# A mixture-of-experts stage on one core: two dense groups instead of three, six sorted into 56 tiles, three rotating return buffers

**Profiler page.** One profiled execution on the slowest core, in us unless ns is written; L12 is line 12 of the kernel. 1 busy time (PEld: TensorE's weight loads), 2 busy tenths in 40 slices (PEclk: granted clock), 3 DMA queues, 4 the chain that ended last, 5 costly groups with the idle time before them and its releaser, 6 DMA issues.

```text
span 1523.6 us, 38875 instructions
## 1 busy us (share of the span) xinstructions
PE 1419.2 (93%) x14805; PEld 1097.5 (72%) x14805; DVE 920.5 (60%) x2386; ACT 837.5 (55%) x1622; POOL 660.8 (43%) x678
## 2 busy tenths in 40 slices
PE   6999999996999999999699998899999999998997
PEld 5776767675777876887466666678888888885864
DVE  3334444434789975434679998775666767656223
ACT  4545554443777875545267776555555556542531
POOL 3244444334234652006677876532234444433034
PEclk9999999998999999999789999999999999999999
DMA  5020320000357632237000000000000000001323
GB/s 160 17 64 8 100 92 28 8 5 1 142 203 274 229 130 72 78 118 274 19 12 2 2 2 2 14 2 6 7 6 8 11 11 7 9 11 41 103 69 87
DMA packets 97824, 92.65 MB, mean 61 GB/s; under 512 B 21869, under 2 KB 71658, under 8 KB 97386
## 3 DMA queue, kind: packets, MB, share of 16 engines
q1 hardware_dynamic: 93034, 80.71, 16.3%
q0 software_dynamic: 4608, 9.45, 2.0%
HBM read 31.92 MB, written 58.21 MB: 59 GB/s over the span
## 4 chain that ended last, share of the span: by engine, by line
PE 57%; issue 14%; POOL 13%; DVE 8%; ACT 4%; DMA 2%; SPq 1%; POOLq 0%; DVEq 0%; ACTq 0%
PE bank L3137 6%; PE bank L3103 6%; PE bank L3097 4%; PE bank L3116 4%; PE bank L1538 4%; POOL s_p L1217 4%; PE bank L1554 4%; PE bank L3128 3%; PE bank L854 2%; PE bank L2505 2%; PE bank L2515 2%; PE bank L874 2%; POOL s_level L467 2%; PE bank L827 2%; POOL s_rows L3564 2%
## 5 line engine op out<-in xcount | busy, mean ns | idle before, releaser
L2887 POOL TENSOR_TENSOR s_p<-s_p,s_inverse 128x616 f32<-128x616 f32 x64 | 78.3, 1229 | 221.5 <-DVE s_inverse L3024 221.5
L1324 ACT COPY s_pT<-bank 77x512 f32<-77x512 f32 (+1 forms) x256 | 135.1, 584 | 71.0 <-PE bank L1538 70.7
L1538 PE MATMUL bank<-ident,s_p 128*77 128x128 f32 (+1 forms) x1024 | 142.2, 287 | 17.0 <-ACT s_p L1315 10.3
L1538 PEld LDWEIGHTS bank<-ident,s_p 128*77 128x77 f32 (+1 forms) x1024 | 117.8, 149 | 45.7 <-ACT s_p L1315 28.9
L1217 POOL TENSOR_TENSOR s_p<-s_p,s_peak 128x1024 f32<-128x1024 f32 x64 | 120.2, 1898 | 33.9 <-DVE s_peak L1408 33.9
L1315 ACT ACTIVATE s_p<-s_p 128x616 f32<-128x616 f32 (+1 forms) x128 | 111.2, 889 | 32.2 <-POOL s_p L1217 27.7
L720 DVE TENSOR_TENSOR s_aT<-bank,s_weight 128x512 f32<-128x512 f32 x64 | 44.3, 692 | 98.8 <-PE bank L864 82.3
L3008 DVE TENSOR_REDUCE s_peak<-bank 128x8 f32<-128x616 f32 x64 | 50.7, 792 | 79.3 <-PE bank L3116 79.3
L2944 ACT ACTIVATE s_p<-s_p 128x616 f32<-128x616 f32 x64 | 46.5, 727 | 82.0 <-DVE s_p L3012 81.9
L1394 DVE TENSOR_TENSOR s_p<-bank,pos_bias 128x1024 f32<-128x1024 f32 x64 | 77.6, 1217 | 21.4 <-PE bank L1527 21.4
L3103 PE MATMUL bank<-pos_bias,s_ctx 128*32 128x128 f32 x3072 | 90.5, 274 | 0.0
(11 more groups left out here) (363 smaller groups left out, 3543.3 us busy)
## 6 DMA issues: line engine op xcount, KB each, us to landing
sorted_tokens<-s_zero SPq DMA_DIRECT2D x4, 5632.0 KB, 19.6
sorted_tokens<-s_zero SPq DMA_DIRECT2D x8, 2560.0 KB, 16.3
routed_tokens<-s_routed SPq DMA_DIRECT2D x24, 256.0 KB, 2.4
s_tokens<-sorted_tokens SPq DMA_DIRECT2D x48, 64.0 KB, 1.8
s_rows<-sorted_tokens SPq DMA_DIRECT2D x48, 64.0 KB, 1.8
x_all<-x SPq DMA_DIRECT2D x8, 256.0 KB, 3.1
w_s_gateup<-s_gateup SPq DMA_DIRECT2D x1, 2048.0 KB
out<-x_all SPq DMA_DIRECT2D x8, 256.0 KB, 2.6
```

Source lines behind the costliest of these rows:

```text
L1324: nc.scalar.copy(pT[0:keys, b % 2, 4 * q:4 * q + 4, :].rearrange("m h t -> m (h t)"), bank[0:keys, flip_bank("p", b, q), :]).then_inc(drai ...
L1538: last = nc.tensor.transpose(bank[0:keys, into, j * T:(j + 1) * T], p[:, b % 2, 4 * q + j, :], core.ident[:, :])
L2887: nc.gpsimd.tensor_tensor(part, part, inverse[:, b % 2, heads].unsqueeze(2).to_broadcast([P, HU, M]), ALU.mult).then_inc(share_ready, 1)
```

**Timings so far.**

| what | before |
|---|---|
| measured time, median of 3 | 1561.71 us (1556.27 to 1563.02) |
| profiled execution: span from first to last instruction | 1523.6 us |
| mean granted TensorE clock | 0.980 |
| PE busy | 1419.2 us (93%) |
| PEld busy | 1097.5 us (72%) |
| DVE busy | 920.5 us (60%) |
| ACT busy | 837.5 us (55%) |
| POOL busy | 660.8 us (43%) |
| chain that ended last | PE 57%, issue 14%, POOL 13%, DVE 8%, ACT 4% |

**Task.**

```python
t = x * jax.lax.rsqrt(jnp.mean(x * x, axis=-1, keepdims=True) + RMS_EPS) * norm_weight
tokens = t.reshape(-1, D)                     # 4096 x 128
gate_scores, expert_idx = jax.lax.top_k(tokens @ gate_w.T, 2)
routing_weights = jax.nn.softmax(gate_scores, axis=-1)
combine = jnp.zeros((T, E)).at[jnp.arange(T)[:, None], expert_idx].add(routing_weights)
def body(acc, params):                        # for each of the eight experts
    W1, B1, W2, B2, c = params                # 128 -> 256 -> 128
    h = jax.nn.gelu(tokens @ W1.T + B1, approximate=False)
    return (acc + c[:, None] * (h @ W2.T + B2), None)
out, _ = jax.lax.scan(body, jnp.zeros_like(tokens), (w1, b1, w2, b2, combine.T))
return x + out
```

**Patch.** DENSE goes from 3 to 2, so 16 dense units and 14 quads (56 tiles) are computed, and the sorted regions grow from 2,560 to 3,072 rows per expert. The last part of stage 3 has eight units instead of sixteen. Results come back in three rotating buffers of a group instead of two; GpSimd starts three gathers per unit instead of two, and three groups are gathered in stage 3 (four before) and the other three (one before) over the first 20 steps of stage 4. VectorE adds two groups in stage 3 (four before) and the others in stage 4. The routing steps of a group in stage 2 start two to four steps earlier, and the dispatch is spread to one batch per step. The last group's moments move into stage 2. Constants of the tile tables get room for 56 tiles. The diff, cut to its core:

```diff
@@ -1634,7 +1634,7 @@
                 if cross:
                     for g in range(1, GROUPS):
                         load_ctx(sp, g)
-                        if following and g >= 2:
+                        if following:
                             following.by_sync(sp, g)
...
@@ -1681,24 +1681,26 @@
     w.s3_count = w.load("s3", "w_s3_count", [P, E3], a["count"][0:E3].unsqueeze(0).to_broadcast([P, E3]))
 
 
-DENSE = 3
+DENSE = 2
 SORTED = GROUPS - DENSE
 TILES3 = SORTED * G * 2 + E3
 QUADS3 = TILES3 // G
+MOST_TILES = max(TILES3, TILES6)
 REGION3 = SORTED * GT
 CLEARINGS3 = 4
-CLEARINGS_AT = {2: (0, 1), 3: (2, 3), 4: (4,), 5: (5,), 6: (6,), 7: (7,)}
+CLEARINGS_AT = {1: (0,), 2: (1, 2), 3: (3,), 4: (4,), 5: (5,), 6: (6,), 7: (7,)}
 FLIGHTS = 4
 TOKENS = SORTED + 1
 UNITS3 = DENSE * E3
 AHEAD_OF_TILES = E3
-RETURNED = 4
-OPEN3 = {"norm": 17, "flip": 19, "keys": 20, "queries": 21, "scores": 23}
+RETURNED, IN_TURN, RETURNS = 3, 3, 3
+ADDED = 2
+OPEN3 = {"norm": 9, "flip": 11, "keys": 12, "queries": 13, "scores": 15}
 DENSE_FIRST = GROUPS - DENSE
-STARTS3 = {1: 1, 2: 9}
+STARTS3 = {1: 1}
 ORDER3 = [g for g in range(DENSE, GROUPS)] + [g for g in range(DENSE)]
 COUNTED, SETTLED = 1, 3
-AHEAD = {G * m + 8: m for m in range(GROUPS - 2)}
+AHEAD = {G * m + 7: m for m in range(GROUPS - 2)}
 SENT = range(DENSE, GROUPS)
 
 
@@ -1707,11 +1709,11 @@
     return {G * (g - DENSE) + phase: g for g in SENT}
 
 
-ROUTED_AT = [[(name, sent_at(phase)[step]) for phase, name in ((16, "ahead or combine"), (12, "xnT"), (13, "logits"))
+ROUTED_AT = [[(name, sent_at(phase)[step]) for phase, name in ((12, "ahead or combine"), (9, "xnT"), (10, "logits"))
               if step in sent_at(phase)] for step in range(BATCH + 1)]
-TOKENS_AT, X_AT, GAP_AT = sent_at(10) | {G * SORTED + 10: 0}, sent_at(12) | {G * SORTED + 12: 0}, sent_at(15)
-CHOSEN_AT, RUNNING_AT, RANKED_AT = sent_at(14), sent_at(15), sent_at(17)
-SENT_AT = {step + k: (g, (2 * k, 2 * k + 1)) for step, g in sent_at(18).items() for k in range(2) if step + k < BATCH}
+TOKENS_AT, X_AT, GAP_AT = sent_at(8) | {G * SORTED + 8: 0}, sent_at(10), sent_at(12)
+CHOSEN_AT, RUNNING_AT, RANKED_AT = sent_at(11), sent_at(11), sent_at(13)
+SENT_AT = {step + n: (g, n) for step, g in sent_at(14).items() for n in range(G)}
...
     hT = sbuf("hT", [P, 2, CHUNKS, GT])
     total = sbuf("total", [P, 2, G, D])
     routed = sbuf("routed", [P, 2, G, D])
-    combineT = sbuf("combineT", [E3, GT])
     zero = sbuf("zero", [P, GT])
...
     done_index = sbuf("done_index", [P, SORTED * G, 2], U32)
     counts = sbuf("counts", [P, E3])
     rows = tokens[:, 0:FLIGHTS, :, :].rearrange("p f n d -> p (f n) d")
+    returned = tokens[:, 0:2 * RETURNS, :, :].rearrange("p (j k) n d -> p j k n d", k=2)
     sorted_xnT = rowsT
-    b1_all = b2_all = h = padded = ends = starts = gaps = passed = skipped = owner = owners = owners_index = None
+    combineT = b1_all = b2_all = h = padded = ends = starts = gaps = passed = skipped = owner = owners = owners_index = None
...
     rows_landed = [sem(f"rows_landed{k}") for k in range(FLIGHTS)]
     routed_stored = [sem(f"routed_stored{k}") for k in range(2)]
-    gathered = [sem(f"gathered{k}") for k in range(2)]
+    gathered = [sem(f"gathered{k}") for k in range(RETURNS)]
...
@@ -1996,9 +1998,7 @@
         if piece in AHEAD:
             scales_of(AHEAD[piece])
         if piece in SENT_AT:
-            g, batches = SENT_AT[piece]
-            for n in batches:
-                dispatch(g, n)
+            dispatch(*SENT_AT[piece])
         if piece == "norm":
             scales_of(GROUPS - 2)
             return
@@ -2006,19 +2006,17 @@
             return
         before.memory(pool)
         scales_of(GROUPS - 1)
-        for step, g in sent_at(18).items():
-            for n in range(G):
-                if step + n // 2 >= BATCH:
-                    dispatch(g, n)
+        for step, sent in SENT_AT.items():
+            if step >= BATCH:
+                dispatch(*sent)
         pool.wait_ge(gap_ready, SORTED + 1)
         for used in core.used:
             pool.sem_clear(used)
         pool.sem_inc(core.set_back, 1)
         add_total(0)
         for k in range(FIRST, UNITS3):
-            if k == E3 * 2 + 1:
-                add_total(1)
-            bring_back(pool, DENSE + (k - FIRST) // G, (k - FIRST) % G)
+            for turn in range(IN_TURN):
+                bring_back(pool, IN_TURN * (k - FIRST) + turn)
             if k == OPEN3["norm"]:
                 following.by_gpsimd(pool, "norm")
             if k == OPEN3["keys"]:
...
@@ -2027,28 +2025,28 @@
 
     def gather(pool, step):
 
-        g, n = DENSE + RETURNED + step // G, step % G
-        if g < GROUPS:
-            bring_back(pool, g, n)
-
-    def bring_back(pool, g, n):
-
-        j, b = g - DENSE, (g - DENSE) * G + n
-        if (j, n) == (0, 0):
+        later, steps = (SORTED - RETURNED) * 2 * G, G * GROUPS - 3 * G
+        for turn in range(min(step, steps) * later // steps, min(step + 1, steps) * later // steps):
+            bring_back(pool, RETURNED * 2 * G + turn)
+
+    def bring_back(pool, turn):
+
+        b, k = divmod(turn, 2)
+        j, n = divmod(b, G)
+        if turn == 0:
             pool.wait_ge(done_ready, 1)
-            for k in range(2):
-                pool.wait_ge(routed_stored[k], QUADS3 // 2 * 16)
-        if j >= 2 and n == 0:
-            pool.wait_ge(added, 2 * (j - 1))
-        for k in range(2):
-            nc.gpsimd.indirect_dma_start(
-                out=rows[:, j % 2 * 2 * G + 2 * n + k, :], out_offset=None, in_=done_dram[:, :],
-                in_offset=bass.IndirectOffsetOnAxis(ap=done_index[:, b, k:k + 1], axis=0)).then_inc(gathered[j % 2], 16)
+            for half in range(2):
+                pool.wait_ge(routed_stored[half], QUADS3 // 2 * 16)
+        if j >= RETURNS and (n, k) == (0, 0):
+            pool.wait_ge(added, 2 * (j - RETURNS + 1))
+        nc.gpsimd.indirect_dma_start(
+            out=returned[:, j % RETURNS, k, n, :], out_offset=None, in_=done_dram[:, :],
+            in_offset=bass.IndirectOffsetOnAxis(ap=done_index[:, b, k:k + 1], axis=0)).then_inc(gathered[j % RETURNS], 16)
 
     def add_results(dve, g):
 
         j = g - DENSE
-        dve.wait_ge(gathered[j % 2], (j // 2 + 1) * G * 2 * 16)
+        dve.wait_ge(gathered[j % RETURNS], (j // RETURNS + 1) * G * 2 * 16)
         dve.wait_ge(x_normed, nth(g) + 1)
         for k in range(2):
             if k:
@@ -2056,7 +2054,7 @@
             for n in range(G):
                 x = core.x[:, home(g) * G + n, :]
                 last = nc.vector.scalar_tensor_tensor(
-                    out=x, in0=rows[:, j % 2 * 2 * G + 2 * n + k, :], scalar=share[:, g * G + n, k:k + 1], in1=x,
+                    out=x, in0=returned[:, j % RETURNS, k, n, :], scalar=share[:, g * G + n, k:k + 1], in1=x,
                     op0=ALU.mult, op1=ALU.add)
             last.then_inc(added, 1)
         dve.wait_ge(added, 2 * j + 2)
...
             if k + 1 not in (FIRST, UNITS3):
                 gelu_of(k + 1)
+            if k == 0:
+                normalise_x(0)
             if group_in(k, 1) is not None:
                 normalise(group_in(k, 1))
...
             last.then_inc(out_used, 1)
 
         if piece in range(BATCH + 3):
-            if piece % G == 3 and piece > G:
+            if piece % G == 2 and piece > G:
...
         dve.wait_ge(w.landed["s3"], w.count["s3"])
         dve.wait_ge(w.landed["s6"], w.count["s6"])
         before.memory(dve)
-        moments_of(GROUPS - 1)
         def unit(k):
...
                 following.by_vector(dve, "first")
             unit(k)
-            if (k - FIRST) % G == 1 and k - FIRST > G:
-                add_results(dve, DENSE + (k - FIRST) // G - 1)
+            if (k - FIRST) % IN_TURN == 1 and k - FIRST > IN_TURN:
+                add_results(dve, DENSE + (k - FIRST) // IN_TURN - 1)
             if k == OPEN3["norm"] - 1:
                 core.wait_set_back(dve)
                 following.by_vector(dve, "norm")
-        add_results(dve, DENSE + RETURNED - 1)
 
...
     def x_of(engine, g):
         if g < DENSE:
             engine.wait_ge(x_ready, g + 1)
-        elif g < DENSE + RETURNED:
+        elif g < DENSE + ADDED:
             engine.wait_ge(added, 2 * (g - DENSE + 1))
         else:
...
```

More of the change, by code:

```diff
@@ L2318, in settle @@
             link(nc.vector.tensor_scalar(gaps[:, :], padded[0:1, 1, :], -1.0, float(REGION3), ALU.mult, ALU.add))
-            tile_start = w.tile_start[:, :].unsqueeze(2).to_broadcast([1, TILES3, E3 - 1])
+            tile_start = w.tile_start[:, 0:TILES3].unsqueeze(2).to_broadcast([1, TILES3, E3 - 1])
             link(nc.vector.tensor_tensor(passed[:, :, :],
@@ L2325, in settle @@
             link(nc.vector.tensor_reduce(owner[:, 1, :], skipped[:, :, :], AX.X, ALU.add))
-            link(nc.vector.tensor_tensor(owner[:, 1, :], owner[:, 1, :], w.tile_start[:, :], ALU.add))
```

(30 more changed lines are left out.)

**Effect.** New time over old: 0.9974, so close to no change.

The kernel after takes 1556.84 us (median of 20 runs, 1552.32 to 1562.95), the kernel before 1562.24 us over 20 runs. The ratio is 0.9974 with a 95% interval of 0.9964 to 0.9985: about 4 us faster. (The two medians lie 5.4 us apart; what follows goes by the ratio.) The profiled execution of after took 1553.88 us.

A forecast was written before the change was run, and what follows sets the result against it. TensorE was taken to set the pace in stage 3. Dense units -33.4, quads +9.7, tail +5, stage 4 +8 and stage 2 +3 gave -7.7 us, so 1554 us, range 1540 to 1573.

The forecast's parts named there:

- The shorter tail of stage 3: End of stage 3: eight dense units fewer save 33.4 us; 5 us charged for fitting in gathers and the last total.
- Two quads: Tiles of stage 3: two more quads at 4.86 us each lie on the path and add 9.7 us.
- Additions in stage 4: Stage 4: 24 more VectorE additions are 12 us, some 8 us showing; sixteen gathers moved there, 15 us, mostly hide.
- Stage 2: Stage 2: one more group routed and dispatched, with its steps closer together, costs 3 us, an estimate.
- The way to the other side: Stage 4: GpSimd's gathers delay 20 steps; gathers, additions, tail stall exposed: +14 us, 1576 us; slower by over 0.5%: 0.22.

**Why the prediction was right in direction and wrong in size.**

**What moved the time.** The kernel went from 1562.24 to 1556.84 us, a ratio of 0.9974 or 4 us less, where 7.7 us less was forecast. The change is two changes of opposite sign. The earlier routing schedule of stage 2, put alone into the kernel before, makes it 16 us faster (1543.0 us against 1559.17 us beside it, ratio 0.9896). All the rest, two dense groups instead of three with 56 tiles, more results gathered and added later, then costs 12 us, and the sum is the measured 4 us. The main cause of that cost is stage 4, the attention with position bias: it grew from 208.8 us in the trace with the new schedule alone to 229.9 us, because VectorE now adds the results of four groups there and not of one. Each block of eight additions stands ahead of the work for the next batches and makes its step 11.9 us long. With the additions of stage 4 left out, the stage takes 210.0 us and the kernel 12 us less (1544.46 us, ratio 0.9895). With GpSimd's gathers in stage 4 left out instead, the stage takes 224.6 us and the kernel 3.6 us less, within the uncertainty, and the steps of 11.9 us stay. Why the kernel gained 12 us without the additions where its stage 4 lost 20 is open in part: the interval of the timed saving is 7 to 18 us, and the stretch ahead of stage 4 differed by several us between traces of the same instructions.

**The shorter tail of stage 3: the difference was right, by errors that cancelled.** The prediction priced the eight dense units taken away at 33.4 us (4.2 us each, the length of the tail before shared among its sixteen units) and charged 5 us for the gathers that must fit into the eight units left, a saving of 28.4 us in all. The tail went from 78.3 to 49.0 us, 29.3 us. But the 66.9 us that the price came from were of the execution profiled first (span 1523.6 us), which has none of the long waits of a second trace of before (span 1559.2 us), where the tail is 78.3 us. A unit with nothing beside it takes 3.5 us; the rest of the 4.2 is mostly the opening of stage 4, which the change leaves in place (35.3 us for eight units and the opening, when no gathers run, is 7.3 us more than eight bare units). And the gathers cost more than 5 us: with the gathers of the tail left out it takes 35.3 us instead of 49.0, 13.7 us less, and the kernel 14.5 us less (1542.97 us, ratio 0.9881). They do not do it by filling GpSimd, which is busy for 25.6 of the 49.0 us. Six of them stand ahead of its work on the scales of the next stage, and TensorE waits 3.8 us for that; later VectorE stands still for 8.8 us with no releaser in the profile and TensorE for 7.4 us with it. Both waits are gone without the gathers. How the gathers bring about the second is not shown, nor whether the writes that clear the regions, which keep the DMA engines over 90% busy beside them, take part.

**Two quads: nearly right.** The prediction added 9.7 us for them. The stretch of tiles grew by 11.4 us, with a quad still at 4.8 us.

**Additions in stage 4: the step that failed most.** The prediction said that 24 more additions are 12 us of VectorE and that 8 us of it would show, and that the gathers there would mostly hide. The stage grew by 20 us. A group of four steps with a block of additions takes 32.0 to 32.9 us, one with neither block nor gathers 26.8 us: 5.2 to 6.1 us a block, some 17 us for three more blocks, more than the additions' own time. The gathers there are the smaller part, 5.3 us for the 24 of after, where before had eight. Three things were left out of the term. The eight additions are one block on which the next group's moments, the biased scores and the addition to x of the current batch all wait, so nothing of it hides, however free the engines are over 60 us. Beside GpSimd's work on the scores the block is 4.75 us long, while the same eight additions take 2.32 us where GpSimd only starts gathers. And TensorE, idle for 4.25 us, comes back at a granted clock of 0.57 for the next 4 us. The mean busy shares of VectorE and TensorE that the prediction argued from, 94%, say nothing of that.

The Trainium skill, SBUF — State Buffer, "Who interferes with whom", says that a VectorE instruction with two SBUF inputs contends with a GpSimd instruction that reads SBUF. The trace is in line with it: the additions read two tiles in SBUF, take 347 ns in the median, and the longest takes 1980 ns, about as long as one of GpSimd's operations on the scores (1901 ns), which run beside the block. No run here takes that GpSimd work away from the additions.

**Stage 2: the wrong sign.** The prediction charged 3 us for a sixth routed group and closer steps. It took the schedule for a cost and had no term for what it moves away from the end of stage 2 and the head of stage 3. In the traces the new schedule with five routed groups ends stage 2 14.2 us earlier and shortens the first eight dense units by 6.3 us. The kernel after, with a sixth group, starts its tiles 11.7 us later than that (631.57 against 619.87 us), and three more traces with the same stage 2 start them at 636.3 to 638.7 us. So the sixth group, with the buffers and clearings that came with it, costs four times the 3 us or more, and the missing term is the 16 us gain of the schedule. Which part of the schedule brings it is only partly settled: sending one batch per step alone brings nothing (1559.24 us, ratio 0.9997), though that kernel leaves more of the dispatch to the head of stage 3. What is left are the earlier phases and the last group's moments inside stage 2. With the schedule alone four indirect DMAs are left for the head of stage 3, with eight in before and twelve in the kernel after; the first eight dense units take 37.4, 43.7 and 44.3 us in these traces, but 36.7 us in the first trace of before, with eight. The phases, the moments and the number of DMAs left were not tried one by one.

**The way to the other side** that was named, GpSimd's gathers delaying the steps of stage 4, is a small part of what happened there (5.3 us of the stage); the additions did the most, and the 12 us exposed that it allowed them were still too few.

**The net.** -33.4 + 9.7 + 5 + 8 + 3 = -7.7 us was forecast. The pieces were -29 and +11 in stage 3, +20 in stage 4, and -9 up to the end of stage 2 in one pair of traces, -8.4 us in those and 4 us in the timed runs. The range of 1540 to 1573 us held the time by luck, because two errors of opposite sign nearly cancelled: the additions of stage 4 cost some 12 us more than charged, and the schedule of stage 2 gave a gain where a cost was charged. The gain was half of what was forecast.

**What to carry to other kernels.**

Price work that is moved into another stage by the instruction that waits behind it, not by the mean busy shares of that stage: here a block of eight short operations at the head of a group cost all of its length and somewhat more (5.2 to 6.1 us a block of 4.75 us), as nothing stood beside it that TensorE could do. When a loop is shortened, look at the engine that runs beside it with a fixed amount of work, and at what stands in order behind that work: 24 gathers cost 13.7 us of a tail that takes 35.3 us without them, though the engine that starts them was half idle. And when a diff reschedules the surroundings to make room for its main idea, time the rescheduling alone: here it is worth more than the whole change.

**What the runs showed of the hardware.**

The same kernel left two traces whose spans differ by 36 us (1523.6 and 1559.2 us) at a stage 4 of nearly equal length (211.7 and 210.0 us). The difference lies in stages 2 and 3, in waits of up to 12 us of one engine whose release the profile cannot place in this core; 45 us of them are in the second trace of before, none in the first, and 23 us in that of after. Those that I followed lie over or just behind unbroken runs of indirect DMAs that GpSimd starts 1.25 us apart, but the first trace has the same runs and no such wait, and halving the bursts of the dispatch changed no time. With the gathers of the tail left out, none of these waits was left in the tail (10.2 us of them with the gathers). So the gathers have a part in those, and their cause beyond that stays open. For a prediction it means that one trace whose span does not fit the timed executions is a poor base for the absolute length of a stretch.
